# A vision tower kernel on eight cores: another division of its feed-forward tail among the engines

## The edit

TensorE mixes one block of W1 (block 3) instead of two, and VectorE three. Block 3 of the first four units is the first hidden work, then blocks 0, 1 and 2 of these units, each block once it is mixed; then the units 4 to 6, all before the first output product. The hidden tiles of all eight units get homes of their own, so none is used twice. The bias sums go from VectorE to GpSimd. For the first five units the last step is split: ScalarE multiplies by the reciprocal root, GpSimd adds `h1`. Two semaphores (`scaled_ready`, `y_summed`) are new.

```diff
@@ -55,7 +55,6 @@
 EPS = 1e-5
 F = 512
 FB = F // D
-HALF_FB = FB // 2
 NE = 8
 LN_MERGE = 0.03
 UNIT = 2
@@ -70,6 +69,9 @@
 EARLY = 3
 DRAIN = STEPS - 4
 AHEAD = (4, 2)
+WIDE_UNITS = 4
+SPREAD_UNITS = 5
+PE_BLOCK = FB - 1
 
 WARM_UP = 6
 LOW, HIGH = (1, 2, 3), (4, 5, 6)
@@ -244,8 +246,13 @@
         gfc2b_col = sb("gfc2b_col", [NE, 1])
         g_all = sb("g_all", [D, NE])
         g_T = sb("g_T", [NE + 1, 1])
-        hid_tiles = [sbs(FB, "hid", [D, 2 * UNIT * C]), [t[:, :, :].rearrange("p b c -> p (b c)")[:, 0:2 * UNIT * C] for t in kvg[0:FB]]]
-        hid = [[t[:, half * UNIT * C:(half + 1) * UNIT * C] for t in tiles] for tiles in hid_tiles for half in range(2)]
+        def flat(t):
+            return t.rearrange("p a c -> p (a c)")
+
+        hid_own = sbs(FB, "hid", [D, 2 * UNIT * C])
+        hid_homes = [(hid_own, 0), (hid_own, 1), (kvg, 0), (kvg, 1), (kvg, 2), (kT, 0), (qT, 0), (kd, 0)]
+        hid = [[(t[:, :] if t is hid_own[k] else flat(t[:, :, :]))[:, third * UNIT * C:(third + 1) * UNIT * C]
+                for k, t in enumerate(tiles[0:FB])] for tiles, third in hid_homes]
         res = sbs(2, "res", [D, UNIT, D])
         centred = sbs(2, "centred", [D, UNIT, D])
         y = sbs(4, "y", [D, UNIT, D])
...
@@ -382,6 +389,13 @@
         ]
         FFN_IN = 16 * (len(ffn_small) + 1 + 2 * NE)
 
+        def need_spare(engine, u):
+            if 0 <= u < SPREAD_UNITS:
+                engine.wait_ge(scaled_ready, u + 1)
+            elif u >= SPREAD_UNITS:
+                engine.wait_ge(scaled_ready, SPREAD_UNITS)
+                engine.wait_ge(y_ready, u + 1 - SPREAD_UNITS)
+
         def turns(opening, steady, closing, last):
             for t in range(STEPS + STAGES - 1):
                 order = opening if t < 3 else steady if t < STEPS else closing if t < STEPS + 3 else last
@@ -393,11 +407,13 @@
         def rows(u):
             return LAST if u == UNITS - 1 else D
 
-        def hid_bank(k):
-            return bank[(0, 1, 4, 5)[k]]
-
-        def flat(t):
-            return t.rearrange("p a c -> p (a c)")
+        pieces = [(u, k) for k in (PE_BLOCK, 0, 1, 2) for u in range(WIDE_UNITS)] + [(u, k) for u in range(WIDE_UNITS, UNITS) for k in range(FB)]
+
+        def piece(u, k):
+            return pieces.index((u, k))
+
+        def hid_bank(p):
+            return bank[(0, 1, 4, 5)[p % 4]]
 
         block = ctx.enter_context(nc.Block())
 
@@ -423,7 +439,10 @@
             sp.dma_start(tvb1[:, :, :], tv_b1.rearrange("e (a p) -> p e a", p=D), allow_slow_non_contiguous=True).then_inc(fw_in, 16)
             for u in range(UNITS):
                 a, n = UNIT_STARTS[u] * C, len(unit_slots(u))
-                sp.wait_ge(y_ready, u + 1)
+                if u < SPREAD_UNITS:
+                    sp.wait_ge(y_summed, u + 1)
+                else:
+                    sp.wait_ge(y_ready, u + 1 - SPREAD_UNITS)
                 if u < UNITS - 1:
                     sp.dma_start(out[a:a + n * C, :].rearrange("(t p) d -> p t d", p=C), y[u % 4][:, 0:n, :]).then_inc(y_out[u % 4], 16)
                 else:
@@ -720,16 +739,32 @@
             act.wait_ge(b2_ps, 1)
             nc.scalar.copy(b2mix[:, :], bank[7][:, 0:D]).then_inc(b2_ready, 1)
             act.wait_ge(w1_ps, 1)
-            nc.scalar.copy(w1T[:, HALF_FB:FB, :], split(bank[2][:, HALF_FB * D:FB * D], HALF_FB, D)).then_inc(w1_kept, 1)
+            nc.scalar.copy(w1T[:, PE_BLOCK, :], bank[2][:, at(PE_BLOCK)]).then_inc(w1_kept, 1)
             act.wait_ge(b1_ready, 1)
 
-            for u in range(UNITS):
+            def keep_hidden(p):
+                u, k = pieces[p]
                 w = len(unit_slots(u)) * C if u < UNITS - 1 else LAST
-                for k in range(FB):
-                    act.wait_ge(hid_ps, FB * u + k + 1)
-                    if k == 0:
-                        need(act, out_ps, u - 3)
-                    nc.scalar.activation(hid[u % 4][k][:, 0:w], hid_bank(k)[:, 0:w], ACT.Relu, bias=b1mix[:, k:k + 1]).then_inc(hid_ready, 1)
+                act.wait_ge(hid_ps, p + 1)
+                nc.scalar.activation(hid[u][k][:, 0:w], hid_bank(p)[:, 0:w], ACT.Relu, bias=b1mix[:, k:k + 1]).then_inc(hid_ready, 1)
+
+            def scaled(u):
+                act.wait_ge(frs_ready, u + 1)
+                act.wait_ge(centred_ready, u + 1)
+                need(act, y_out[u % 4], 16 * (u // 4))
+                for t in range(len(unit_slots(u))):
+                    ins = nc.scalar.activation(y[u % 4][:, t, :], centred[u % 2][:, t, :], ACT.Copy, scale=frs[u % 2][:, t:t + 1])
+                ins.then_inc(scaled_ready, 1)
+
+            for p in range(piece(6, FB - 1) + 1):
+                keep_hidden(p)
+            scaled(0)
+            scaled(1)
+            scaled(2)
+            scaled(3)
+            for k in range(FB):
+                keep_hidden(piece(7, k))
+            scaled(4)
 
         @block.gpsimd
         def _(pool):
@@ -927,6 +962,8 @@
 
             turns(opening, steady, closing, last)
 
+            pool.wait_ge(slot_known, 1)
+            first = pool.value_load(first_slot[0:1, 0:1], min_val=0, max_val=SECOND)
             pool.wait_ge(g_ready, 1)
             nc.gpsimd.tensor_tensor(b1_terms[:, :, :], tvb1[:, :, :], g_all[:, :].unsqueeze(2).broadcast_to([D, NE, FB]), ALU.mult).then_inc(b1_step, 1)
             for i, half in enumerate((4, 2, 1)):
@@ -935,11 +972,31 @@
             pool.wait_ge(b1_step, 4)
             nc.gpsimd.tensor_tensor(b1mix[:, :], b1_terms[:, 0, :], b1nat[:, :], ALU.add).then_inc(b1_ready, 1)
 
-            for u in range(UNITS):
+            pool.wait_ge(b2_ready, 1)
+            pool.wait_ge(hn_ready, STEPS)
+            for a, n in ((0, EARLY_SLOTS), (EARLY_SLOTS, SLOTS - EARLY_SLOTS)):
+                here = hn_kept[:, bass.ds(first + a, n), :]
+                nc.gpsimd.tensor_tensor(here, here, b2mix[:, :].unsqueeze(1).broadcast_to([D, n, D]), ALU.add).then_inc(fhnb_ready, 1)
+            pool.wait_ge(ln_ready, 1)
+            own = h1_kept[:, bass.ds(first + KEPT_SLOTS, SLOTS - KEPT_SLOTS), :]
+            nc.gpsimd.tensor_tensor(own, own, lnb.unsqueeze(1).broadcast_to([D, SLOTS - KEPT_SLOTS, D]), ALU.add).then_inc(h1_shifted, 1)
+            pool.wait_ge(h1_shifted, 2)
+
+            def reciprocal_root(u):
                 n, p = len(unit_slots(u)), rows(u)
                 pool.wait_ge(fve_ready, u + 1)
-                need(pool, y_ready, u - 1)
+                need_spare(pool, u - 2)
                 nc.gpsimd.tensor_tensor(frs[u % 2][0:p, 0:n], fve[u % 2][0:p, 0:n], half_neg[0:p, 0:n], ALU.pow).then_inc(frs_ready, 1)
+
+            def summed(u):
+                pool.wait_ge(scaled_ready, u + 1)
+                h1 = h1_kept[:, bass.ds(first + UNIT_STARTS[u], len(unit_slots(u))), :]
+                nc.gpsimd.tensor_tensor(y[u % 4][:, :, :], y[u % 4][:, :, :], h1, ALU.add).then_inc(y_summed, 1)
+
+            for u in range(UNITS):
+                reciprocal_root(u)
+                if 1 <= u <= SPREAD_UNITS:
+                    summed(u - 1)
 
         @block.vector
         def _(dve):
@@ -1506,24 +1563,30 @@
             nc.vector.scalar_tensor_tensor(g_all[:, :], bank[0][:, 0:NE], 1.0 / TOK, gfc2b[:, :], ALU.mult, ALU.add)
             nc.vector.tensor_scalar(g_T[0:NE, :], bank[0][0:NE, 64:65], 1.0 / TOK, gfc2b_col[:, :], ALU.mult, ALU.add).then_inc(g_ready, 1)
             dve.wait_ge(g_ready, 1)
-            for k, (t, tv, start, blocks) in enumerate([(w1T, tv1, w1nat, slice(0, HALF_FB)), (w2T, tv2, w2nat, slice(0, FB))]):
-                for e in range(NE):
+            def mixed(t, tv, start, blocks, e):
+                return nc.vector.scalar_tensor_tensor(flat(t[:, blocks, :]), flat(tv[:, e, blocks, :]), g_all[:, e:e + 1],
+                                                      flat((start if e == 0 else t)[:, blocks, :]), ALU.mult, ALU.add)
+
+            for e in range(NE):
+                for k in (0, 1):
                     if e > 0:
-                        dve.wait_ge(mix_step, NE * k + e)
-                    nc.vector.scalar_tensor_tensor(flat(t[:, blocks, :]), flat(tv[:, e, blocks, :]), g_all[:, e:e + 1],
-                                                   flat((start if e == 0 else t)[:, blocks, :]), ALU.mult, ALU.add).then_inc(mix_step, 1)
-
-            def biased(a, n):
-                dve.wait_ge(b2_ready, 1)
-                here = hn_kept[:, bass.ds(first[0] + a, n), :]
-                nc.vector.tensor_tensor(here, here, b2mix[:, :].unsqueeze(1).broadcast_to([D, n, D]), ALU.add).then_inc(fhnb_ready, 1)
+                        dve.wait_ge(mix_step, 2 * (e - 1) + k + 1)
+                    mixed(w1T, tv1, w1nat, slice(k, k + 1), e).then_inc(mix_step, 1)
+            for e in range(NE):
+                if e > 0:
+                    dve.wait_ge(mix_step, 2 * NE + e)
+                mixed(w1T, tv1, w1nat, slice(2, 3), e).then_inc(mix_step, 1)
+            for e in range(NE):
+                if e > 0:
```

(55 more changed lines are left out.)

## The program it belongs to

```python
gh = relu(einsum('bsd,hd->bsh', x, gfc1_w) + gfc1_b)
g = (einsum('bsh,eh->bse', gh, gfc2_w) + gfc2_b).mean(axis=1)
W1m = W1 + einsum('be,efd->bfd', g, tv_W1)
b1m = b1 + g @ tv_b1
W2m = W2 + einsum('be,edf->bdf', g, tv_W2)
b2m = b2 + g @ tv_b2
lng = ln_g + LN_MERGE * (tv_ln_g - ln_g).sum(axis=0)
lnb = ln_b + LN_MERGE * (tv_ln_b - ln_b).sum(axis=0)
h = relu(einsum('bsd,bfd->bsf', x, W1m) + b1m[:, None, :])
out = einsum('bsf,bdf->bsd', h, W2m) + b2m[:, None, :]
res = x + out
mu, var = res.mean(axis=-1, keepdims=True), res.var(axis=-1, keepdims=True)
return (res - mu) * rsqrt(var + LN_EPS) * lng + lnb
```

## Where the time went without the edit

| what | value |
|---|---|
| median of three runs | 220.83 us (220.16 to 220.84) |
| profiled execution, its own time | 221.43 us |
| its span, slowest core (5) | 219.7 us |
| spans of the eight cores | 216.9 to 219.7 us |
| busy in the span: TensorE, VectorE, ScalarE, GpSimd | 95%, 82%, 62%, 43% |
| gate values ready | 186.3 us |
| mixing of W2 ends on VectorE | 196.7 us |
| bias sums on VectorE (W2's bias onto `hn`, the norm's onto `h1`) | 196.6 to 199.0 us |
| residual sums of the eight units start | 199.86, 201.68, 205.13, 207.39, 209.66, 211.90, 213.87, 215.21 us |
| last step of the last unit starts | 217.39 us |

### One profiled run, no edit

How to read it: one execution, slowest core, us unless ns; L and a number is a source line. 1 busy time by engine, 2 the same in 40 slices (tenths; PEclk the granted TensorE clock), 3 DMA queues, 4 the chain that set the end, 5 groups by cost and what they waited for, 6 DMA issues and landing times.

```text
span 219.7 us, 9551 instructions; the slowest of 8 cores (216.9 to 219.7 us)
## 1 busy us (share of the span) xinstructions
PE 207.9 (95%) x3339; PEld 181.7 (83%) x3339; DVE 179.9 (82%) x842; ACT 136.3 (62%) x579; POOL 94.0 (43%) x255
## 2 busy tenths in 40 slices
PE   7989898999999999999999999999999998999990
PEld 6477586989998989999898989898877886889990
DVE  6466778787989899898989898999997746997795
ACT  2026674858587877768687877877667534593050
POOL 2633445453555627354555637362733521201232
PEclk9999999999999999999999999999999889999998
DMA  4566997000000000000000000000000000000111
GB/s 97 97 144 177 279 292 75 4 3 3 4 1 6 0 4 3 4 6 3 3 6 3 0 4 3 4 4 4 3 4 4 0 0 3 0 0 1 51 48 54
DMA packets 13900, 7.72 MB, mean 35 GB/s; under 512 B 5442, under 2 KB 12471, under 8 KB 13854
## 3 DMA queue, kind: packets, MB, share of 16 engines
q1 hardware_dynamic: 13600, 6.75, 12.7%
q10 hardware_dynamic: 254, 0.37, 0.8%
HBM read 6.30 MB, written 0.82 MB: 32 GB/s over the span
## 4 chain that ended last, share of the span: by engine, by line
PE 76%; issue 9%; POOL 5%; DVE 3%; DMA 2%; SPq 1%; ACT 1%; POOLq 0%; DVEq 0%; ACTq 0%
PE bank L1645 5%; PE bank L1622 4%; PE bank L1692 4%; PE bank L1693 4%; PE bank L2131 3%; PE bank L1658 3%; PE bank L1678 3%; PE bank L1672 3%; PE bank L1666 3%; PE bank L1853 3%; PE bank L1977 3%; PE bank L1741 3%; PE bank L1627 3%; PE bank L1684 3%; PE bank L1749 2%
## 5 line engine op out<-in xcount | busy, mean ns | idle before, releaser
L768 POOL TENSOR_TENSOR oscale<-ovar,half_neg 128x2 f32<-128x2 f32 (+1 forms) x13 | 9.0, 691 | 32.1 <-DVE ovar L1058 32.0
L1622 PE MATMUL bank<-Yd,Bm 32*32 32x32 f32 x800 | 16.7, 194 | 0.6 <-DVE Yd L1318 0.6
L1645 PE MATMUL bank<-Xd,newblk 32*32 32x32 f32 x800 | 16.5, 195 | 0.6 <-DVE newblk L1041 0.6
L1692 PE MATMUL bank<-SA,xs 128*128 128x256 f32 x50 | 15.8, 400 | 0.0
L1693 PE MATMUL bank<-SB,xs 128*128 128x256 f32 x50 | 15.8, 399 | 0.0
L497 ACT COPY xs<-xs 51x259 f32<-51x259 f32 (+1 forms) x13 | 5.2, 398 | 17.1 <-DVE xs L1207 17.1
L1645 PEld LDWEIGHTS bank<-Xd,newblk 32*32 32x32 f32 x800 | 11.1, 106 | 5.2 <-DVE newblk L1041 1.4
L942 POOL TENSOR_TENSOR frs<-fve,half_neg 128x2 f32<-128x2 f32 (+2 forms) x8 | 5.2, 648 | 23.6 <-DVE fve L1569 23.6
L1080 DVE SCALAR_TENSOR_TENSOR state<-state,gsl,bank 128x128 f32<-128x128 f32 x25 | 8.5, 340 | 8.3 <-PE bank L1678 8.1
L1622 PEld LDWEIGHTS bank<-Yd,Bm 32*32 32x32 f32 x800 | 11.5, 105 | 4.5 <-DVE Yd L1318 1.0
L820 POOL TENSOR_TENSOR expo<-euler,logit 128x4 f32<-128x4 f32 x13 | 13.2, 1017 | 4.1 <-ACT logit L524 4.1
(11 more groups left out here) (222 smaller groups left out, 744.7 us busy)
## 6 DMA issues: line engine op xcount, KB each, us to landing
tv<-in_L_ffn_tv_W_dram SPq DMA_DIRECT2D x16, 256.0 KB
out_dram<-y SPq DMA_DIRECT2D x5, 128.0 KB, 1.8
xt<-in_x_dram SPq DMA_DIRECT2D x1, 331.5 KB
rhs_all<-in_projections_dram ACTq DMA_DIRECT2D x1, 257.0 KB
w1nat<-in_L_ffn_W_dram SPq DMA_DIRECT2D x1, 256.0 KB
w2nat<-in_L_ffn_W_dram SPq DMA_DIRECT2D x1, 256.0 KB
xt<-in_x_dram SPq DMA_DIRECT2D x1, 204.0 KB
cwA<-in_taps_dram SPq DMA_DIRECT2D x2, 96.0 KB
```

Of the source, the lines that this page charges most:

```text
L768: nc.gpsimd.tensor_tensor(oscale[:, 0:n], ovar[:, 0:n], half_neg[:, 0:n], ALU.pow).then_inc(oscale_ready, 1)
L1622: ins = mm(blk[sub(r), b], Bm[s % 3][sub(r), b, sub(r)], Yd[s % 3][sub(r), b, :], start=True, stop=True)
L1645: ins = mm(xps[sub(r), b], newblk[k][sub(r), b, :], Xd[s % 3][sub(r), b, :], start=True, stop=True)
L1692: mm(t, xs[f % 2][:, now:now + C], SA[:, 0:256], start=True, stop=False)
```

## Expected

TensorE bounds up to the first unit's output product, then VectorE at about 2.27 us a unit. First output product 2.4 us later, fifth residual sum unmoved near 209.7, then 1.04 us saved less up to 0.2: 219.9 us (218.8 to 221.2).

## Timing with the edit

Slower: a run takes 2.4% more time than it did.

The changed kernel takes 225.84 us (median of 4 runs, 225.27 to 228.01) beside 220.84 us of the kernel before: ratio 1.0235, 95% interval 1.0187 to 1.0284. It is slower by about 5 us. Each median here is over all executions of a kernel, while each ratio is worked out without the slow ones, in which the cores of one die show a lower clock, and so need not be the quotient of two medians. The slowest core of its profiled execution is core 1, span 224.4 us (221.3 to 224.4 over the cores), where the execution shown of before had core 5 and 219.7 us.

A forecast was written before the change was run, and what follows sets the result against it.

The forecast's parts named there:

- Blocks 0 and 1 keep about their 4.2 us: VectorE's mixing of W1: with three blocks to mix, the first two would take about 4.2 us, as before.
- Block 2 about 3 us, W2 0.78 us an operation: VectorE's mixing: block 2 adds eight dependent operations of about 0.37 us, 3 us together; W2 keeps 0.78 us, ending near 199.7.
- TensorE's hidden work of 11 us without a break up to the first output product: TensorE during VectorE's mixing: hidden blocks of seven units, 20 at 0.45 us and 8 at 0.26, from 189.4 to about 200.3.
- VectorE at 1.75 us a unit, and so TensorE's 1.87 us as the pace of the first five units: Output of five units: VectorE sheds a 0.52 us last step, needing 1.75 us; TensorE's 1.87 us sets the pace, up to 209.7.
- From the fifth unit's sum to the last one's, 5.55 us less 1.04 us plus up to 0.2: Residual sums: 5.55 us before; two last steps fall out, 1.04 us; TensorE's hidden blocks of the last unit give back up to 0.2.
- GpSimd's long additions beside VectorE's mixing slow both: Strongest way to slower, during the mixing: with the late reciprocal roots, 1.5 us gives 221.6 us; slower overall had chance 0.24.
- GpSimd's sums holding back its reciprocal roots: GpSimd's queue: sums late in it delay its reciprocal roots; part of the same 1.5 us way to slower, 221.6 us.
- the forecast gain: Whole kernel: time from 220.83 to 219.9 us, end from 219.7 to about 218.8; faster by over 0.3% had chance 0.51.

## Afterwards

### Why the prediction was wrong

The prediction was 219.9 us (218.8 to 221.2), faster; 225.84 us was measured.

The main cause is that the long additions on GpSimd (W2's bias onto 13 chunks and the norm's bias onto 3) ran beside VectorE's mixing of W1 and shut it out, one VectorE operation for each addition: an operation of 345 ns took up to 2705 ns beside an addition of 2666 ns. With these sums put back on VectorE, and all else of the change kept, the kernel took 221.53 us, a ratio of 0.9985 (0.9945 to 1.0025) to the kernel before instead of 1.0235. In the other direction, the kernel before with these sums alone moved to GpSimd took 226.71 us, ratio 1.0227. By the trace the additions cost 4.86 us ahead of the first residual sum, which stood 21.64 us behind the gate values and 16.78 with the sums back on VectorE. The larger part is the lateness of the weights. TensorE waited 2.81 us for W1, and W2's mixing ended 4.10 us later (18.02 instead of 13.92 us behind the gate values). On the one core whose clock stayed up these alone put the first residual sum at 20.37 us, 3.59 us late. The granted clock, at 0.50 behind that wait on seven of eight cores, made 24 hidden blocks take 10.94 us on the core shown instead of 9.26. Of these 1.7 us, 1.27 reached its first residual sum. With the wait filled by spare products, the same blocks took 9.16 us on all cores; that kernel's ratio, 1.0177, does not differ from 1.0235 beyond the intervals.

The Trainium skill's page "SBUF — State Buffer", section "Who interferes with whom", states that a VectorE instruction with two inputs from SBUF contends with a GpSimd instruction that reads SBUF, and that the port pair is an exclusive lock. The 2705 ns beside 2666 ns agree, and so does the run with the additions cut into 16 (longest operation on W1 542 ns, ratio 1.0100).

Step by step:

- "Blocks 0 and 1 keep about their 4.2 us": this is the step that failed. The sum put the cost of GpSimd's additions beside them at nothing, and they took 8.6 us (186.08 to 194.65 us). Without the additions on GpSimd they took 4.45 us, so neither the third block nor the alternation of short operations was at fault.
- "Block 2 about 3 us, W2 0.78 us an operation": right (2.96 and 0.78 us), since the additions were over by then.
- TensorE's hidden work of 11 us without a break up to the first output product: the size was right, as the run with the sums on VectorE showed (28 blocks in 10.98 us), the start was 0.4 us later than estimated, and in the changed kernel the break of 2.8 us and the lower clock fell into it.
- VectorE at 1.75 us a unit, and so TensorE's 1.87 us as the pace of the first five units: the number came out (7.33 us for four) by luck, both sizes and the engine were wrong. The output products of two units start 3.57 us before the next ones (205.22 and 208.79 us), 1.79 us a unit; the 3.73 us that the forecast halved hold the end of the last product too. VectorE set the pace: its residual sums start at 209.13, 211.00, 212.87 and 214.74 us, 1.87 us apart, and behind the first of these it waits for TensorE no more. The last step that left it gave back 0.40 us a unit (2.27 less 1.87) and not 0.52, since the aggregation of the statistics, 0.91 us behind their start before, still starts 0.51 us behind it. The rows, two of before and two of after, are:

```profile
208.26 0.48 DVE L1560 BATCH_NORM_STATS2 fst<-res 128x6 f32<-128x128 f32 x2
...
209.17 0.24 DVE L1566 BATCH_NORM_AGGREGATE fmv<-fst 128x2 f32<-128x6 f32 x2
...
209.99 0.47 DVE L1619 BATCH_NORM_STATS2 fst<-res 128x6 f32<-128x128 f32 x2
210.50 0.25 DVE L1625 BATCH_NORM_AGGREGATE fmv<-fst 128x2 f32<-128x6 f32 x2
```

- From the fifth unit's sum to the last one's, 5.55 us less 1.04 us plus up to 0.2: measured 5.10 us. A small miss of 0.4 us or more, mostly by the same cause: VectorE's last step of unit 5 met GpSimd's addition for unit 4 and took 0.68 us instead of 0.33. The two last steps that fell out gave 0.38 and 0.49 us (from sum to sum 2.24 to 1.86 and 1.97 to 1.48), 0.87 in all and not 1.04.
- "GpSimd's long additions beside VectorE's mixing slow both" was named as the strongest way to slower, but as 1.5 us. It was sized as a loss of rate, where each addition in fact costs its whole length, and it was not followed on: late blocks stop TensorE, and the stopped TensorE lost its clock on seven of eight cores. The other half of that warning, GpSimd's sums holding back its reciprocal roots, did not come true: the additions were over at 193.97 us, and the first root started at 209.00.

By the trace the forecast gain would not have come even without the collision; the ratio of 0.9985 alone does not decide it, as its interval holds the 0.4% that were forecast. With the sums on VectorE the first residual sum stands 16.78 us behind the gate values instead of 13.88, and the units then need 12.42 us instead of 15.35: 2.90 us lost, 2.93 us won. Worked out from its sum, the forecast had the first figure at about 16.2 us and the second at about 12.1; each misses by a few tenths of a microsecond, together the 0.9 us that it promised.

### What to carry to other kernels

Before work moves to GpSimd, look at what VectorE runs at that time: if its operations read two tensors from SBUF, count the full length of each GpSimd instruction as a stop of VectorE, and place the work elsewhere. Cutting it into short instructions saved only about half of the delay here. An engine with few busy microseconds is not free for that reason. Then follow the delay to TensorE: behind a wait of 2.8 us there, the lower clock made the next 24 hidden blocks 1.7 us longer on the core shown, of which 1.3 us reached the first residual sum.

### What the runs showed of the hardware

Not every VectorE operation was shut out. Rows of the changed kernel, VectorE (the statistics of two units, the first without and the second beside an addition, and the last step of unit 5), then GpSimd:

```profile
207.87 0.49 DVE L1619 BATCH_NORM_STATS2 fst<-res 128x6 f32<-128x128 f32 x2
...
211.86 0.48 DVE L1619 BATCH_NORM_STATS2 fst<-res 128x6 f32<-128x128 f32 x2
...
218.82 0.68 DVE L1603 SCALAR_TENSOR_TENSOR y<-centred,frs,kept 128x128 f32<-128x128 f32 x1
...
211.69 0.84 POOL L994 TENSOR_TENSOR y<-y,kept 128x256 f32<-128x256 f32 x1
...
218.63 0.72 POOL L994 TENSOR_TENSOR y<-y,kept 128x256 f32<-128x256 f32 x1
```

The statistics at 211.86 us, with one input tensor, run wholly beside the addition at 211.69 and take 0.48 us as ever. The last step at 218.82, with two input tensors in SBUF, ends just behind the addition of 218.63 to 219.35. The number of inputs in SBUF is what tells the two apart here, but they are different operations, and no run varied the inputs alone. The trace of the kernel before had a sign of the collision too: GpSimd's sums of 4 columns for `b1mix` took 442 ns there, beside VectorE's operations of 256 columns and 485 ns, and 200 ns in the changed kernel, beside operations of 128 columns. The two rows, before and after:

```profile
188.04 0.44 POOL L936 TENSOR_TENSOR b1mix<-b_terms,b1nat 128x4 f32<-128x4 f32 x1
...
187.30 0.20 POOL L973 TENSOR_TENSOR b1mix<-b_terms,b1nat 128x4 f32<-128x4 f32 x1
```

The second unexpected thing is that the clock differed between cores after the same wait: of eight cores that idled 2.8 us, one kept its clock, and the hidden blocks took 9.26, 10.8 to 10.95, or 12.29 us. In the kernel before with the sums on GpSimd, seven of eight lost it after 3.0 us. Why one core kept it stays open.
